# Eight experts: every token through every expert, or each expert once over its own rows

**Profiler page.** One profiled execution on the slowest core, in us unless ns is written; L12 is line 12 of the kernel. 1 busy time (PEld: TensorE's weight loads), 2 busy tenths in 40 slices (PEclk: granted clock), 3 DMA queues, 4 the chain that ended last, 5 costly groups with the idle time before them and its releaser, 6 DMA issues. The chain is left out here.

```text
span 1772.3 us, 31308 instructions
## 1 busy us (share of the span) xinstructions
PE 1548.4 (87%) x12987; PEld 770.2 (43%) x12987; DVE 744.7 (42%) x1684; ACT 728.6 (41%) x982; POOL 272.7 (15%) x328
## 2 busy tenths in 40 slices
PE   4888997888995999788899989979977899898998
PEld 1545553555553444335434433634442353353336
DVE  5646643636642333457247220033342652562102
ACT  1343452343452333356656522223324474664222
POOL 4329102419200000006300000000000161000000
PEclk9898998898996999999999999989998999999999
DMA  1000001000006000000000100030000000001000
GB/s 68 2 2 2 3 2 43 2 2 2 2 2 220 28 1 6 0 1 2 1 1 2 72 0 0 1 132 0 1 6 0 1 2 1 1 2 72 1 0 13
DMA packets 7712, 30.97 MB, mean 17 GB/s; under 512 B 1168, under 2 KB 2224, under 8 KB 7008
## 3 DMA queue, kind: packets, MB, share of 16 engines
q1 hardware_dynamic: 7568, 28.90, 4.5%
HBM read 25.75 MB, written 3.15 MB: 16 GB/s over the span
## 5 line engine op out<-in xcount | busy, mean ns | idle before, releaser
L753 ACT ACTIVATE prob<-ps 128x1024 f32<-128x1024 f32 (+1 forms) x320 | 282.9, 936 | 318.6 <-PE ps L724 255.1
L659 DVE TENSOR_REDUCE negrows<-ps 128x2 f32<-128x512 f32 x384 | 244.8, 686 | 84.8 <-PE ps L885 47.4
L767 POOL TENSOR_TENSOR kept<-prob,const 128x256 f32<-128x256 f32 x128 | 89.2, 730 | 511.3 <-ACT prob L753 475.2
L806 PE MATMUL ps<-prob,const 128*32 128x256 f32 (+1 forms) x2560 | 159.2, 361 | 0.0
L416 PE MATMUL ps<-xn,early 128*128 128x512 f32 (+1 forms) x288 | 136.4, 625 | 21.4 <-DMA early<-in_moe 18.0
L806 PE MATMUL ps<-prob,v 128*32 128x256 f32 (+1 forms) x1792 | 113.0, 347 | 1.1 <-ACT prob L753 1.1
L356 ACT ACTIVATE sq<-ps 128x512 f32<-128x512 f32 x56 | 33.4, 597 | 169.2 <-PE ps L327 169.1
L428 ACT ACTIVATE k<-ps,vec 128x1024 f32<-128x1024 f32 x56 | 62.1, 1113 | 96.6 <-PE ps L416 96.6
L595 POOL TENSOR_SCALAR rounded_qk<-ya,early 128x256 bf16<-128x256 f32 x64 | 61.0, 959 | 246.9 <-ACT ya L428 125.4
L806 PEld LDWEIGHTS ps<-prob,const 128*32 128x32 f32 x2560 | 77.0, 110 | 48.6 <-issue 13.6
L416 PEld LDWEIGHTS ps<-xn,early 128*128 128x128 f32 (+1 forms) x288 | 55.9, 198 | 96.5 <-issue 52.7
(11 more groups left out here) (267 smaller groups left out, 2396.2 us busy)
## 6 DMA issues: line engine op xcount, KB each, us to landing
early<-in_moe SPq DMA_DIRECT2D x14, 512.0 KB, 9.4
early<-in_feed SPq DMA_DIRECT2D x2, 3072.0 KB, 10.4
late<-in_late SPq DMA_DIRECT2D x1, 3885.0 KB, 15.1
early<-in_early SPq DMA_DIRECT2D x1, 1248.0 KB, 6.6
xw<-in_xT SPq DMA_DIRECT2D x4, 256.0 KB, 3.5
ctx<-in_ctxT SPq DMA_DIRECT2D x4, 256.0 KB, 3.9
x_kept<-xw SPq DMA_DIRECT2D x2, 512.0 KB, 2.7
xn_kept<-xn SPq DMA_DIRECT2D x4, 256.0 KB, 2.4
```

The lines of the kernel that those rows point to most:

```text
L659: op = dve.tensor_reduce(to, src, AX.X, ALU.max, negate=True)
L753: act.activation(K.prob[:, slot(n, i), :, 0:w], K.ra_pair(part.name, "t", b, h)[:, :, 0:w], ACT.Exp, scale=scale).then_inc(*K.ra.free((par ...
L767: pool.tensor_tensor(K.kept[:, i, a, :, :], src, K.C("upper").unsqueeze(1).broadcast_to((P, 2, P)), ALU.mult).then_inc(*K.m.done("kept", p ...
L806: mm = pe.matmul(bank[32 * j:32 * j + 32, at + q0:at + q1], ones if at else value, moving, start=(first and step == 0), stop=(last and ste ...
```

**Timings so far.**

- median of 3 runs: 1771.87 us (1762.47 to 1774.8)
- the profiled execution: 1773.97 us, its span 1772.3 us
- TensorE busy: 1548.4 us (87% of the span)
- VectorE, ScalarE, GpSimd busy: 744.7, 728.6, 272.7 us
- mean granted clock of TensorE: 0.948
- the router's stage: from about 551 to 562 us of the span
- 555 to 575 us, router and the start of the experts: TensorE busy 9.59 us, granted clock 0.55, 383 GB/s
- 600 to 704 us, experts of the first pass: TensorE busy 100.72 us, granted clock 1.00, ScalarE 35.43, VectorE 31.20

**Computes.**

```python
E = 8; K = 2; CAP_RATIO = 1.05
xf = x.reshape(T, D)                                  # 2048 x 128, normalized
gates = jax.nn.softmax(xf @ Wg.T, axis=-1)
topw, topi = jax.lax.top_k(gates, K)
C = int(round(K * T * CAP_RATIO / E))                 # 538
...
within = cnt < C                                      # a place among the expert's rows
pos = jnp.where(within, cnt, C)
buf = jnp.zeros((E, C + 1, D), xf.dtype).at[e_ord, pos].add(x_disp)[:, :C]
h = jax.nn.gelu(jnp.einsum('ecd,edh->ech', buf, W1) + b1[:, None, :], approximate=False)
y = jnp.einsum('ech,ehd->ecd', h, W2) + b2[:, None, :]   # hidden width 512
y_ord = y[e_ord, jnp.minimum(pos, C - 1)] * within[:, None].astype(y.dtype)
...
out = jnp.einsum('tk,tkd->td', cw, y_tk)
```

**Change tried.** The router now also gives each token's two choices a row number (a slot) in a table of 8 x 540 rows in DRAM. GpSimd scatters the normalized tokens, turned to token-major in the first loop, into that table with 32 indirect transfers of 128 rows (512 bytes each); then each expert reads its 540 rows, TensorE turns them to feature-major, both layers run once per expert, and the result is stored token-major in a second table. Each pass gathers its tokens' two result rows with 16 indirect transfers of 128 rows, VectorE mixes them by the weights, and TensorE brings the sum back to feature-major. The first pass's gather stands at the end of the router's stage; the second's (and one of no use in the last pass) is issued in the second loop, after the last attention. The table is cleared in each pass of the first loop. The weights of the experts and of layer 1 are read during the router, ahead of the rows.

```diff
+SLOT_TILES = 5
+SLOT_ROWS = -(-CAPACITY // SLOT_TILES)                 # 108
+SLOTS = SLOT_TILES * SLOT_ROWS                         # 540
+NO_SLOT = EXPERTS * SLOTS
...
+    for s in range(HALVES):
+        bank = K.rv.claim("by_token", s)
...
+            mm = pe.transpose(bank[:, tile(i)], K.xn[:, tile(4 * s + i)], K.C("ident"))
...
+        step(dve.tensor_copy(K.put_at[:, c, :], put), f"put_at{c}")
+
+def dispatch_pool(K, pool, slots):
+
+    pool.wait_ge(*K.m.since("gate", "max"))
+    for c in range(2):
+        pool.wait_ge(*K.m.since("gate", f"put_at{c}"))
+        for n in range(TOKENS // P):
+            pool.indirect_dma_start(slots[:, :], bass.IndirectOffsetOnAxis(ap=K.put_at[:, c, n:n + 1], axis=0),
+                                    K.by_token[:, n, :], None).then_inc(*K.m.done("put", c, n, n=16))
...
 def experts_pe(K, pe):
...
+        for m in range(4):
+            for s in range(2):
...
+                pe.matmul(bank[:, 0:SLOT_HALF], K.expert(e, 0, m),
+                          K.slots_turned[e % 2][:, s * SLOT_HALF:(s + 1) * SLOT_HALF], start=True,
+                          stop=True).then_inc(*K.ra.fill("up", e, m, s))
...
+            for t in range(lo, hi):
+                for m in range(4):
+                    mm = pe.matmul(bank[0:SLOT_ROWS, tile(t - lo)],
+                                   K.hidden[e % 2][:, m, t * SLOT_ROWS:(t + 1) * SLOT_ROWS], K.expert(e, 1, m),
+                                   start=(t == lo and m == 0), stop=(t == hi - 1 and m == 3), skip_group_check=True)
...
+    turned(0)
     up(0)
...
+    turned(1)
     for e in range(EXPERTS):
...
+        if e + 1 < EXPERTS:
+            up(e + 1)
+        if e + 2 < EXPERTS:
+            turned(e + 2)
+        down(e)
...
+def experts_sp(K, sp, slots, results, moe, late):
+    for e in range(EXPERTS):
+        at = slice(2 * HID * e, 2 * HID * (e + 1))
+        sp.dma_start(K.early[:, at], moe[:, at]).then_inc(*K.m.done(f"expert{e}_loaded", n=16))
+
+    def load(e):
+        if e == 0:
+            sp.wait_ge(*K.m.since("put", 1, TOKENS // P - 1))
+        if e >= 2:
+            sp.wait_ge(*K.rv.full("slots", e - 2, 1))
+        sp.dma_start(K.slots[e % 2], slot_rows(slots, e)).then_inc(*K.m.done(f"slots{e % 2}_loaded", e, n=16))
+
+    sp.dma_start(K.late[:, :], late).then_inc(K.later_loaded, 16)
+    load(0)
+    load(1)
+    for e in range(EXPERTS):
+        if e + 2 < EXPERTS:
+            load(e + 2)
+        sp.wait_ge(*K.ro.freed("down", e, 1))
+        sp.dma_start(slot_rows(results, e), K.result[e % 2]).then_inc(*K.m.done(f"result{e % 2}_stored", e, n=16))
+
+def get_pool(K, pool, results, at):
+
+    pool.tensor_copy(K.get_now[:, :, :], K.get_at[:, :, at]).then_inc(*K.m.done("next", "get"))
+    pool.tensor_copy(K.share_now[:, :, :], K.share[:, :, at]).then_inc(*K.m.done("next", "share"))
+    pool.wait_ge(*K.m.since("next", "get"))
+    for t in range(TILES):
+        for c in range(2):
+            pool.indirect_dma_start(K.got[:, c, t, :], None, results[:, :],
+                                    bass.IndirectOffsetOnAxis(ap=K.get_now[:, c, t:t + 1], axis=0)).then_inc(
+                *K.m.done("got", c, t, n=16))
+    pool.wait_ge(*K.m.since("got", 1, TILES - 1))
+
+def mix_dve(K, dve):
+
+    dve.wait_ge(*K.m.since("next", "share"))
+    dve.wait_ge(*K.m.since("got", 1, TILES - 1))
+    for c in range(2):
+        for t in range(TILES):
+            if c == 0:
+                op = dve.tensor_scalar(K.mixed[:, t, :], K.got[:, 0, t, :], K.share_now[:, 0, t:t + 1], None, ALU.mult)
+            else:
+                op = dve.scalar_tensor_tensor(out=K.mixed[:, t, :], in0=K.got[:, 1, t, :],
+                                              scalar=K.share_now[:, 1, t:t + 1], in1=K.mixed[:, t, :],
+                                              op0=ALU.mult, op1=ALU.add)
+            op.then_inc(*K.m.done("mixed", c, t))
+        dve.wait_ge(*K.m.since("mixed", c, TILES - 1))
...
 def layer1_pe(K, pe):
-    experts_pe(K, pe)
+    mixed_in_pe(K, pe)
...
+def layer1_pool(K, pool, i, results):
     attention_pool(K, pool, "a1", "upper")
+    pool.wait_ge(*K.ro.full("a2", "o", TURNS[-1]))
+    get_pool(K, pool, results, bass.ds(TILES - i * TILES, TILES))
...
                 def _(pool):
+                    pool.dma_reset(range(lo, hi + 1))
                     pool.sem_clear(range(lo, hi + 1))
...
+                    rows = slots[0:NO_SLOT, :].rearrange("(p a t) f -> p a (t f)", p=SLOT_ROWS, a=4)
+                    sp.dma_start(rows, K.nothing.unsqueeze(1).broadcast_to((SLOT_ROWS, 4, K.nothing.shape[1]))).then_inc(
+                        *K.m.done("cleared", 0, n=16))
...
+            @block.gpsimd
+            def _(pool):
+                dispatch_pool(K, pool, slots)
+                pool.wait_ge(*K.m.since("put", 1, TOKENS // P - 1))
+                pool.wait_ge(*K.m.since("gate_exp", 1))
+                for e in (EXPERTS - 2, EXPERTS - 1):
+                    pool.wait_ge(*K.m.since(f"result{e % 2}_stored", e))
+                get_pool(K, pool, results, slice(0, TILES))
```

More of the change, by code:

```diff
@@ L22 @@
 BF16 = mybir.dt.bfloat16
+U32, I32 = mybir.dt.uint32, mybir.dt.int32
 ACT = mybir.ActivationFunctionType
@@ L198, in __init__ @@
         self.small = sb("small", [48, 3 * P + P])
-        self.expertsel = sb("expertsel", [P, EXPERTS, P], BF16)
         self.logits = sb("logits", [P, TOKENS // P, EXPERTS])
-        self.weight = sb("weight", [P, TOKENS // P, EXPERTS])
-        self.weight_now = sb("weight_now", [P, TILES, EXPERTS])
+        self.share = sb("share", [P, 2, TOKENS // P])
+        self.share_now = sb("share_now", [P, 2, TILES])
+        self.token_id = sb("token_id", [P, TOKENS // P], I32)
+        self.put_at = sb("put_at", [P, 2, TOKENS // P], U32)
+        self.get_at = sb("get_at", [P, 2, TOKENS // P], U32)
+        self.get_now = sb("get_now", [P, 2, TILES], U32)
         self.xw = sb("xw", [P, PASS])
@@ L235, in __init__ @@
             "p (a n e) -> p a n e", a=12, e=EXPERTS)
-        self.gcol = sb("gcol", [P, 8, 16])
+        self.gcol = sb("gcol", [P, 16, 16])
         self.onehot = sb("onehot", [P, 2, 16, EXPERTS], BF16)
@@ L242, in __init__ @@
         self.lm = self.weighed[0:48, 0, :].bitcast(BF16)
[L243 to L246, removed]
+        flat = self.k.rearrange("p g t -> p (g t)")
+        self.by_token = flat[:, 0:TOKENS].rearrange("p (n f) -> p n f", f=P)
+        self.nothing = flat[0:SLOT_ROWS, TOKENS:TOKENS + NO_SLOT // SLOT_ROWS * P // 4]
+        self.hidden = [x.rearrange("p g t -> p (g t)")[:, 0:4 * SLOTS].rearrange("p (m s) -> p m s", m=4)
+                       for x in (self.q, self.k)]
+        self.slots = [x[0:SLOT_ROWS, 0:SLOT_TILES * P] for x in (self.ya, self.yb)]
+        self.slots_turned = [self.sq[:, 0:SLOTS], self.yc[:, 0:SLOTS]]
+        self.result = [x[0:SLOT_ROWS, 0:SLOT_TILES * P] for x in (self.xn, self.xw)]
+        flat = self.v.rearrange("p t h d -> p (t h d)")
+        self.leafsel_in = flat[0:48, 0:3 * PASS]
+        self.bias2 = flat[:, 3 * PASS:4 * PASS].rearrange("p (e f) -> p e f", e=EXPERTS)
+        self.got = flat[:, 0:2 * PASS].rearrange("p (c t f) -> p c t f", c=2, f=P)
+        self.mixed = flat[:, 2 * PASS:3 * PASS].rearrange("p (t f) -> p t f", f=P)
+        self.x_next = flat[:, 3 * PASS:4 * PASS]
         self.stat = sb("stat", [P, 2, 8])
@@ L1116, in layer0_pe @@
     norm_pe(K, pe, "l2", K.xw, added(K, "wp_cross"))
+    for s in range(HALVES):
+        bank = K.rv.claim("by_token", s)
+        pe.wait_ge(*K.rv.freed("l2", "c", s))
+        for i in range(4):
+            mm = pe.transpose(bank[:, tile(i)], K.xn[:, tile(4 * s + i)], K.C("ident"))
+        mm.then_inc(*K.rv.fill("by_token", s))
     bank = K.rv.claim("logits")
-    pe.wait_ge(*K.rv.freed("l2", "c", 1))
+    pe.wait_ge(*K.rv.room("logits"))
     for t in range(TILES):
@@ L1161, in layer0_dve @@
     norm_dve(K, dve, "l2", K.xn)
+    for s in range(HALVES):
+        dve.wait_ge(*K.rv.full("by_token", s))
+        dve.tensor_copy(K.by_token[:, bass.ds(i * TILES + 4 * s, 4), :],
+                        K.rv.bank("by_token", s).rearrange("p (t f) -> p t f", f=P)).then_inc(
+            *K.rv.free(("by_token", s)))
     dve.wait_ge(*K.rv.full("logits"))
@@ L1227, in router_dve @@
     for c in range(2):
-        oh, a = g[:, 5 + 4 * c], g[:, 3 + 4 * c]
+        oh, kept, at = g[:, 5 + 4 * c], g[:, 3 + 4 * c], g[:, 10 + c]
         place = K.ro.bank("place", c)[:, 0:P].rearrange("p (n e) -> p n e", e=EXPERTS)
+        some, get, put, spare = (col[:, 8 + 4 * c + n, :] for n in range(4))
+        dve.tensor_copy(spare, K.token_id[:, :]).then_inc(*K.m.done("gate", f"token{c}"))
         dve.wait_ge(*K.ro.full("place", c))
-        step(dve.scalar_tensor_tensor(out=a, in0=place, scalar=float(CAPACITY), in1=oh, op0=ALU.is_lt,
+        step(dve.scalar_tensor_tensor(out=kept, in0=place, scalar=float(CAPACITY), in1=oh, op0=ALU.is_lt,
@@ L1232, in router_dve @@
```

(193 more changed lines are left out.)

**Effect.** The edit saved 5.1% of the run time.

The changed kernel took 1681.01 us (median of 4 runs, 1678.73 to 1682.35) against 1773.34 us before: a ratio of 0.949, 95% interval 0.945 to 0.953, or 92 us less. The profiled execution has a span of 1680.7 us.

The account below looks back on a forecast made before the run. TensorE was taken to bound the kernel where the change acts. Experts 104, moves 58, longer chain 30, gate's transposes and clearing 8 and clock 7 sum to 207 us against 257, so 50 us less: 1722 us, range 1675 to 1772.

Parts of the forecast that it names:

- The price of the moves: Indirect transfers on the path, 32 scattering and 16 gathering: 1.2 us each, 58 us in all (24 to 91).
- The hidden gathers: Second pass's 16 gathering transfers: hide under its leaves, so nothing was added for them.
- the price of the experts' second layer: Experts' second layer: 40 weight loads at 0.21 us, the pace of the gate's product, 8.4 us per expert.
- VectorE's steps ahead of the first scatter: Router's stage: VectorE's further steps before the first transfer lengthen the chain by 4 us.
- The gate's transposes and the clearing: The gate's extra transposes and clearing the table: 8 us added together.
- The landings and the first load: Around the indirect transfers: landings and the first load lengthen the chain by 8 us.
- The start of the first expert: First expert: the first transposes and the up layer's start lengthen the chain by 3 us.
- The clock: TensorE's clock, idle through the moves: some 7 us added; it was 0.55 around the router before.
- The whole way back: After the mixing: the way back to feature-major, 7 us in both passes.
- The mixing: After the gathers: mixing the result rows lengthens the chain by 5 us.
- the last result's store: Behind the last expert: storing its result lengthens the chain by 3 us.
- strongest way to a slower kernel: Indirect transfers cost GpSimd 3 us each: 86 us more, ending at 1808 us; slower by over 1% had chance 0.11.

**Why the prediction was right in its direction and low in its size.**

The prediction said that the experts would cost 104 us in place of 257, and that the indirect transfers and the work around them would give 103 of these 153 us back, which makes 1722 us. It measured 1681.0 us, 92 us less than before where 50 were forecast: the direction and the plan of the sum were right, and one of its prices was far off.

**The main cause of the gain** is the number of columns that TensorE streams through the experts: for each expert 2160 in the first layer (8 products of 270) and 2560 in the second (20 of 128), once, where the dense form streams 8192 in each of the two layers. The experts' stage of before took 128.5 us in each pass, 257 us in all, with TensorE busy for all of the 92 us from 600 to 692 us:

```profile
600.00:692.00 92.00, 92.00 (x218) 38.91 (x217) 27.60 (x13) 28.00 (x25) 0.00 (x0) 1.00 0.00 0
```

The new stage takes 78.1 us. With the old kernel's products cut from 512 to 270 columns a half, and everything else of it kept (weights read twice, the gates' broadcasts, the activations, VectorE's multiplications), it took 1678.9 us, 91 us less than the 1769.9 us of before, where 93 us were worked out from the columns: TensorE's columns set that stage, and the rest of what the change drops sets little of it. That this time is close to the changed kernel's is a coincidence: the cut kernel streams about half of the dense form's columns and has no indirect transfers, while the changed one streams a quarter to a third of them and pays for the transfers.

**The price of the moves** was put at 48 indirect transfers x 1.2 = 58 us. It is 60.3 us: 32 scatters 1.27 us apart and 16 gathers 1.25 us apart, with TensorE idle. The closeness is luck, since 1.2 us was the middle between a plain issue (0.49 us) and a plain landing (1.9 us), and no row had an indirect transfer. That the scatters stand whole on the path is shown: with each of them issued twice the kernel took 1723.6 us, 42.6 us more, where 32 x 1.27 = 40.6. For the first pass's gathers no run was made; the trace has TensorE idle for 31 us around them.

**The hidden gathers**, the 16 that are issued in the second loop for the second pass, were said to cost nothing. With them left out the kernel took 1681.4 us, against 1681.0.

**The step that failed** is the price of the experts' second layer. Each of its 40 records was put at 0.21 us, 8.4 us for an expert, "paced by weight loads". It takes 4.53 us, 0.113 us a record, so that this term was 8 x 3.9 = 31 us too dear, and with the layer done twice the kernel grew by 37.8 us, where that price asks for 67. The 0.21 us came from the gate's product, whose 16 loads took 3.35 us, and the trace of before shows in what state it ran. Stretches of that kernel around it (us, then busy us of PE, PEld, DVE, ACT, POOL, granted clock, DMA share, GB/s):

```profile
543.00:545.60 2.60, 0.25 (x1) 0.00 (x0) 1.34 (x2) 1.85 (x4) 0.00 (x0) 1.00 0.12 46
545.60:549.00 3.40, 3.31 (x16) 3.31 (x16) 0.04 (x1) 0.00 (x0) 0.00 (x0) 0.54 0.35 124
```

and of the changed kernel, the same product behind the new transposes:

```profile
545.40:547.30 1.90, 1.24 (x8) 0.84 (x8) 1.31 (x3) 0.53 (x1) 0.00 (x0) 1.00 0.76 291
547.30:549.30 2.00, 1.96 (x17) 1.86 (x16) 0.69 (x1) 0.00 (x0) 0.00 (x0) 1.00 0.74 292
```

TensorE had done next to nothing for 2.6 us before the first and got a clock of 0.54, about 1.2 GHz; with eight transposes ahead of it, the same 16 loads ran at 1.00, 2.4 GHz, in 1.86 us and not 3.35, 0.116 us each. The price was read at half the clock of the stage it was used for. At 0.116 us it would have given 4.7 us for the 40 records, near the 4.53 us measured, so the runs refute the size of the price and not the idea of pricing by loads. The Trainium skill, "TensorE: Matmul & The Clock Gate", Part 2, says that the next weights are loaded while the present product streams; the trace agrees, with 17.7 us of loads beside 18.2 and 18.1 us of products in the two groups of the second layer:

```profile
L1330 PE MATMUL ps<-early,k 128*108 128x128 f32 x160 | 18.2, 273 | 0.1
...
L1330 PEld LDWEIGHTS ps<-early,k 128*108 128x108 f32 x160 | 17.7, 173 | 0.3 <-issue 0.3
```

**The sum term by term.** The added work was put at 207 us; it is 257 - 91.6 = 165 us. The experts were 26 us too dear (104 for 78.1; the first layer took 4.05 us and not 3.6, which takes some of the 31 us back), the moves 2 us too cheap, and the rest 18 us too dear (45 for 27). In that rest:

- VectorE's steps ahead of the first scatter, put at 4 us, cost nothing: the first scatter starts 10.0 us into the router, with the second choice still being worked out.
- The gate's transposes and the clearing cost under 4 us net in both passes and not 8.
- The landings and the first load took 4.3 + 1.7 = 6.0 us and not 8. The start of the first expert, put at 3, lies inside the 78.1 us.
- The clock, put at 7 us, cost 2 us at the first expert, again inside the 78.1 us (1.16 and 5.51 us for work that takes 0.63 and 4.05 later). The dense stage paid as much at its own start, where its first 16 records took 9.11 us and not 6.87. On the way back to feature-major the clock was 0.50 in both passes (718.9 to 722.3 and 1199.9 to 1203.8 us), and 16 records of 128 columns took 3.75 and 3.79 us. Against the 1.86 us of the gate's 16 loads at 1.00, I estimate 1.9 us of low clock in each pass. The whole way back took about the 7 us that it was put at.
- The mixing took 3.9 us and not 5.
- Dearer than said were the last result's store (4.6 us for 3) and the change of stage of the second pass, put at nothing: 11.8 - 3.8 = 8.0 us where 133.7 - 128.5 = 5.2 us stood before.

The 9.11 us of the dense stage's start, as the trace of before has them:

```profile
569.14 9.11 PE L416 MATMUL ps<-xn,early 128*128 128x512 f32 x16 [9.34 <-DMA early<-in_moe]
```

**Where layer 1's weights are read** explains at most some 3 of the 92 us: with that transfer moved behind the first rows the kernel took 1684.0 us, 3.0 us more, and the intervals of the two ratios overlap. The wait of 3 to 6 us at the third expert that I expected of it didn't appear in the trace.

The prediction's strongest way to a slower kernel, indirect transfers at 3 us each, fell by the 1.27 us of the trace.

What stays open: the stretch before the first loop's last norm and the one to the end are together 2.2 us longer, and no run was made for that. Nor was it tried what sets the 0.113 us of the second layer's records, the load of 108 columns or the 128 columns of the product, or how much fewer, larger indirect transfers would give back of the 60 us.

**What to carry to other kernels.**

Before a row's time is used as a price elsewhere, read the granted clock of that very stretch: 3.35 us at 0.54 became 1.86 us at 1.00 for the same 16 loads, and the price read at 0.54 was 31 us too dear in the sum. Sending rows to their experts pays when the columns saved on a bounding TensorE (here 257 us down to 78) exceed the issues of the indirect transfers, counted one after the other at 1.27 us for 128 rows (60 us here), and the landings, the store, the mixing and the way back around them (27 us here); the transfers that another stage covers count nothing. Doubling one suspected cost in place, and cutting the other in the old kernel, each came within 2 us of what had been worked out for it.

**What the runs showed of the hardware.**

An indirect transfer of 128 rows of 512 bytes holds GpSimd for 0.94 to 0.97 us (the first of a run a little longer) and the next follows after 0.30 us, scattering and gathering much alike. That pace doesn't move with the load on the transfers: the scatters came 1.27 us apart while the weights were still being read (409 GB/s from 565 to 584 us) and 1.27 us apart after (54 GB/s from 584 to 605 us). The Trainium skill, "Perfetto Trace Analysis", in the section "DMA Instruction — SWDGE (GPSIMD)", says that such a record ends when the descriptors are written and not when the data has moved; the trace agrees, with 0.97 us for a record and 2.3 us from issue to landing.

The length of a load's record is not the pace of loads: in the second layer a load of 108 columns of fp32 is 173 ns long as a record, and yet 40 of them and their 40 products took 4.53 us, 0.113 us each. What is loaded there is the hidden layer of 108 tokens, and the expert's weights stream past it, 128 columns a record. With all these loads the second layer's records of an expert cost hardly more than the 4.05 us of the first layer's 16 records of 270 columns: 5120 columns against 4320, 0.88 and 0.94 ns each.
